# Second layer of a four-layer image model: patch stores and reloads moved between stages, third window size folded on 128 partitions

## What was changed

The output block's SyncE now stores all three sizes and loads only the first size's `u` between the second and the third store; the other two reloads are issued in the windows block. Semaphores `pat_stored` outlive the first block. The cut of the third size goes to ScalarE (five of nine rows) and GpSimd (four), none to VectorE. GpSimd makes the nine diagonal matrices `dw`. The second size's sum comes after the first pair of groups. The third size comes back on 128 partitions: the upper six window rows on 64 of them, the lower six on the other 64, in runs of 72 elements. All its adds are on VectorE. The lower half is copied by ScalarE into the lower partitions of x's second plane, and the weights for those channels are repeated there, so that the projection sums the halves.

```diff
@@ mamba_output_and_cut, SyncE
-            for j in range(2):
+            for j in range(3):
+                if j == 2:
+                    hold(sp, s["sp_go"], pat_stored[0], 16)
+                    for h in range(2):
+                        sp.dma_start(u[0][64 * h:64 * h + 64, :, :], two_halves(pat_d, 0, h)).then_inc(u_loaded[0], 16)
                 hold(sp, s["sp_go"], s[f"cut{j}"], SIDE[j])
-                sp.dma_start(pat_d[j].rearrange("(c f) -> c f", c=CB), flat[j]).then_inc(s[f"st{j}"], 16)
-
-            for j in range(2):
-                hold(sp, s["sp_go"], s[f"st{j}"], 16)
-                for h in range(2):
-                    sp.dma_start(u[j][64 * h:64 * h + 64, :, :], two_halves(pat_d, j, h)).then_inc(u_loaded[j], 16)
+                sp.dma_start(pat_d[j].rearrange("(c f) -> c f", c=CB), flat[j]).then_inc(pat_stored[j], 16)
@@ ScalarE, GpSimd, VectorE
-            cutting(lambda o, i: act.activation(o, i, ACT.Copy), 2, range(4, 7))
+            cutting(lambda o, i: act.activation(o, i, ACT.Copy), 2, range(0, 5))
-            cutting(lambda o, i: pool.tensor_scalar(o, i, 1.0, 0.0, ALU.mult, ALU.add), 2, range(7, SIDE[2]))
+            cutting(lambda o, i: pool.tensor_scalar(o, i, 1.0, 0.0, ALU.mult, ALU.add), 2, range(5, SIDE[2]))
-            cutting(dve.tensor_copy, 2, range(4))
@@ windows_attend_and_fold, SyncE
-            sp.dma_start(pat_d[2].rearrange("(c f) -> c f", c=CB), flat[2]).then_inc(s["cut"], 16)
-            hold(sp, s["sp_go"], s["cut"], 16)
-            for h in range(2):
-                sp.dma_start(u[2][64 * h:64 * h + 64, :, :], two_halves(pat_d, 2, h)).then_inc(u_loaded[2], 16)
+            for j in (1, 2):
+                hold(sp, s["sp_go"], pat_stored[j], 16)
+                for h in range(2):
+                    sp.dma_start(u[j][64 * h:64 * h + 64, :, :], two_halves(pat_d, j, h)).then_inc(u_loaded[j], 16)
...
-                c = slice(q * PIECE_C, (q + 1) * PIECE_C)
-                sp.dma_start(flat[2][c, :], att_d[2].rearrange("(c f) -> c f", c=CB)[c, :]).then_inc(s["flat2"], 16)
+                by_rows = att_d[2].rearrange("(c a r) -> c a r", c=CB, a=AREA[2])[q * PIECE_C:(q + 1) * PIECE_C]
+                half = n2 * n2 // 2
+                for p in range(2):
+                    to = parts[CB * p + q * PIECE_C:CB * p + (q + 1) * PIECE_C, 0:AREA[2] * half]
+                    sp.dma_start(to.rearrange("c (a r) -> c a r", r=half), by_rows[:, :, p * half:(p + 1) * half]
+                                 ).then_inc(s["flat2"], 16)
@@ GpSimd
+            for t in range(9):
+                pool.tensor_scalar(dw[:, t, :], ident[:, :], wp[:, t:t + 1], None, ALU.mult).then_inc(s["dw"], 1)
...
-            fold_part(pool, 1, (0,), s["add3"])
@@ ScalarE
+            act.wait_ge(s["half"], 4)
+            act.activation(x[CB:, 1, SEAM * IMG:], fold[CB:, :], ACT.Copy).then_inc(s["x_lower"], 1)
@@ VectorE
-            for t in range(9):
-                dve.tensor_scalar(dw[:, t, :], ident[:, :], wp[:, t:t + 1], None, ALU.mult).then_inc(s["dw"], 1)
+            def add_windows():
+                for q, (c0, c1) in enumerate(((0, st2), (st2, k2))):
+                    for i in range(k2):
+                        a = q * k2 + i
+                        im = bass.AP(fold.tensor, fold.offset + i * IMG + c0,
+                                     [fold.ap[0], [st2 * IMG, n2 // 2], [1, c1 - c0], [st2, n2]])
+                        fl = bass.AP(parts.tensor, parts.offset + (i * k2 + c0) * (n2 * n2 // 2),
+                                     [parts.ap[0], [n2, n2 // 2], [n2 * n2 // 2, c1 - c0], [1, n2]])
...
+                        dve.tensor_tensor(im, im, fl, ALU.add).then_inc(s["add2"], 1)
+            def halve():
...
+                to = x[0:CB, 1, 0:ROWS * IMG]
+                dve.tensor_tensor(to, to, fold[0:CB, :], ALU.add).then_inc(s["x_upper"], 1)
             sum_windows(0)
-            sum_windows(1)
             for first in range(0, NGR, 2):
                 if first == NG[0] + 2:
                     sum_windows(2)
                 scale_and_taps(first)
+                if first == 0:
+                    sum_windows(1)
-            fold_part(dve, 0, (0, 1), s["add2"])
-            finish_part(0)
-            fold_part(dve, 1, (1,), s["add3"])
-            finish_part(1)
+            dve.wait_ge(s["flat2"], 2 * 16 * PIECES)
+            add_windows()
+            halve()
@@ TensorE
-                pe.wait_ge(s["x_done"], 1 if n // 2 < BEFORE_SEAM else 2)
+                if n == 0:
+                    pe.wait_ge(s["x_upper"], 1)
+                if n // 2 == BEFORE_SEAM and n % 2 == 0:
+                    pe.wait_ge(s["x_lower"], 1)
@@ weights
+        load(self.w3[CB:, 1, 0:C], v["w3t"][2 * CB:3 * CB, :])
```

More of the change, by code:

```diff
@@ L935, in two_halves, with mamba_output_and_cut @@
     return dram[j].rearrange("(w h c p) -> h c w p", h=2, w=HW[j], c=CB)[h, :, w0:w1]
-def mamba_output_and_cut(nc, sem, x_in, x, kept, ahead, y_d, y_stored, gate_d, flat, u, u_loaded, pat_d):
+def mamba_output_and_cut(nc, sem, x_in, x, kept, ahead, y_d, y_stored, gate_d, flat, u, u_loaded, pat_d, pat_stored):
     with ExitStack() as ctx:
@@ L953, in mamba_output_and_cut @@
         s = {k: sem("c_" + k) for k in ("x0", "x1", "x2", "x3", "f0", "f1", "f2", "r0", "r1", "g0", "g1", "both", "gated",
-                                        "mm", "out", "mm_c", "conv", "cut0", "cut1", "cut2", "st0", "st1",
+                                        "mm", "out", "mm_c", "conv", "cut0", "cut1", "cut2",
                                         "padded", "sp_go", "pool_go")}
@@ L1082, in mamba_output_and_cut, with windows_attend_and_fold @@
     nc.all_engine_barrier()
-def windows_attend_and_fold(nc, sem, x, kept, ahead, flat, u, u_loaded, pat_d, att_d):
+def windows_attend_and_fold(nc, sem, x, kept, ahead, flat, parts, u, u_loaded, pat_d, pat_stored, att_d):
     with ExitStack() as ctx:
@@ L1124, in windows_attend_and_fold @@
         gain = [sb(f"gain{j}", [128, HW[j]]) for j in range(3)]
-        fold = sb("fold", [CB, 2, (SEAM + OVER) * IMG])
+        ROWS = SEAM + OVER
+        fold = sb("fold", [128, ROWS * IMG])[:, :]
         first_1 = ahead.room[:, 0:L]
@@ L1132, in windows_attend_and_fold @@
         s = {k: sem("e_" + k) for k in (
-            "cut", "dw", "total", "se1", "mean", "se2", "hidden", "se3", "gain", "mm_y", "mm", "scaled", "tapped", "att",
-            "st0", "st1", "st2", "flat0", "flat1", "flat2", "clear", "add0", "add1", "add2", "add3", "seam", "half", "x_done",
+            "dw", "total", "se1", "mean", "se2", "hidden", "se3", "gain", "mm_y", "mm", "scaled", "tapped", "att",
+            "st0", "st1", "st2", "flat0", "flat1", "flat2", "clear", "add0", "add1", "add2", "half", "x_upper", "x_lower",
             "mm_first", "first", "mm_x", "out", "sp_go", "pe_go")}
@@ L1190, in _ @@
                 hold(sp, s["sp_go"], s["st2"], 32 * (q + 1))
-                c = slice(q * PIECE_C, (q + 1) * PIECE_C)
-                sp.dma_start(flat[2][c, :], att_d[2].rearrange("(c f) -> c f", c=CB)[c, :]).then_inc(s["flat2"], 16)
+                by_rows = att_d[2].rearrange("(c a r) -> c a r", c=CB, a=AREA[2])[q * PIECE_C:(q + 1) * PIECE_C]
[4 more added lines that the diff above has]
+                                 ).then_inc(s["flat2"], 16)
         @block.gpsimd
         def _(pool):
-            pool.memset(fold[:, :, :], 0.0).then_inc(s["clear"], 1)
+            for t in range(9):
+                pool.tensor_scalar(dw[:, t, :], ident[:, :], wp[:, t:t + 1], None, ALU.mult).then_inc(s["dw"], 1)
+            pool.memset(fold[:, :], 0.0).then_inc(s["clear"], 1)
+            pool.wait_ge(s["clear"], 1)
             for j in range(2):
@@ L1203, in _ @@
                     pool.tensor_tensor(im, im, fl, ALU.add).then_inc(s[f"add{j}"], 1)
-            pool.wait_ge(s["clear"], 1)
-            pool.wait_ge(s["flat2"], 16 * PIECES)
-            fold_part(pool, 1, (0,), s["add3"])
         @block.scalar
@@ L1273, in scale_and_taps @@
                                              grouped(scaled, n, NSC), ALU.add, ALU.add).then_inc(s["att"], 1)
[L1275 to L1283, removed]
-                    dve.tensor_scalar(v, v, 0.5, None, ALU.mult).then_inc(s["half"], 1)
-                    dve.wait_ge(s["half"], 2 * part + i + 1)
-                to = x[0:CB, 1, part * SEAM * IMG:(part * SEAM + rows) * IMG]
-                dve.tensor_tensor(to, to, fold[:, part, 0:rows * IMG], ALU.add).then_inc(s["x_done"], 1)
+            def add_windows():
[6 more added lines that the diff above has]
+                                     [parts.ap[0], [n2, n2 // 2], [n2 * n2 // 2, c1 - c0], [1, n2]])
+                        if i == st2 or (i == 0 and a):
+                            dve.wait_ge(s["add2"], a)
+                        dve.tensor_tensor(im, im, fl, ALU.add).then_inc(s["add2"], 1)
+                dve.wait_ge(s["add2"], 2 * k2)
@@ new lines, in halve @@
+            def halve():
```

(31 more changed lines are left out.)

## The computation

```python
xc = _conv1x1(x, w1, b1)
for nw in WINDOWS:                       # 4, 8, 12
    s = H // nw                          # 16, 8, 5
    k = s + H % nw                       # 16, 8, 9
    hi = (jnp.arange(nw) * s)[:, None] + jnp.arange(k)[None, :]
    patches = xc[:, :, hi][..., hi]
    u3 = patches.transpose(0, 1, 3, 5, 2, 4).reshape(N, C * k * k, nw * nw)
    u4 = u3.reshape(-1, C, k, k)
    a = _se(_conv1x1(u4, w2, b2), wse1, wse2) + _dwconv3x3(u4, wpos, bpos)
    a3 = a.reshape(N, C * k * k, nw * nw)
    p = a3.reshape(N, C, k, k, nw, nw).transpose(0, 1, 4, 2, 5, 3)
    folded = jnp.zeros((N, C, H, W), xc.dtype).at[:, :, hidx, widx].add(p)
    cnt = jnp.zeros((H, W), xc.dtype).at[hidx, widx].add(jnp.ones((nw, k, nw, k), xc.dtype))
    out_list.append(folded / cnt[None, None, :, :])
out = _conv1x1(jnp.concatenate(out_list, axis=1) + x, w3, b3)
```

## The kernel as it stood

| | us |
| --- | --- |
| timed runs | 2398.6, 2340.6 (median 2369.6) |
| the profiled execution's own time | 2301.5 |
| its span | 2299.5 on the slowest core, 2282.5 to 2299.5 over eight |
| granted clock | 0.935 to 0.939 |
| last copy of the cut ends | about 1496.7 |
| windows block's first instructions | 1505.2 |
| last attended result, first half of the projection starts | 1627.5 |
| third size complete in `flat` | about 1656.5 |
| gated layer's first instructions | about 1703.4 |

### One profiled run, no edit

How to read it: one execution, slowest core, us unless ns; L and a number is a source line. 1 busy time by engine, 2 the same in 40 slices (tenths; PEclk the granted TensorE clock), 3 DMA queues, 4 the chain that set the end, 5 groups by cost and what they waited for, 6 DMA issues and landing times. The chain is left out here.

```text
span 2299.5 us, 30848 instructions; the slowest of 8 cores (2282.5 to 2299.5 us)
## 1 busy us (share of the span) xinstructions
PE 1819.4 (79%) x11638; PEld 1003.5 (44%) x11638; DVE 1771.3 (77%) x1353; ACT 1147.0 (50%) x1984; POOL 1301.2 (57%) x633
## 2 busy tenths in 40 slices
PE   7897436888788788888887875667468999989998
PEld 3332123444444444444454441134223333368886
DVE  1798437899999999999999993669476767344666
ACT  3575344565757576665748440200103666635554
POOL 0242128899999999999999980005100112234563
PEclk9898758999999999999999997879879999989999
DMA  2368994361725354361727208494500000000000
GB/s 61 89 221 241 253 180 107 80 191 40 220 56 155 106 126 144 82 186 47 214 56 196 61 10 264 152 190 77 65 0 1 1 2 2 1 1 4 8 8 11
DMA packets 115778, 224.82 MB, mean 98 GB/s; under 512 B 44952, under 2 KB 51664, under 8 KB 115248
## 3 DMA queue, kind: packets, MB, share of 16 engines
q1 hardware_dynamic: 115632, 222.85, 37.3%
HBM read 151.81 MB, written 71.00 MB: 97 GB/s over the span
## 5 line engine op out<-in xcount | busy, mean ns | idle before, releaser
L714 POOL TENSOR_TENSOR b_hid<-b_hid,b_c_row 128x1024 f32<-128x1024 f32 x240 | 565.9, 2364 | 66.5 <-ACT b_carry L767 44.6
L860 PE MATMUL b_p_op<-b_diag_b,b_dtx_t 128*128 128x128 f32 x3072 | 398.1, 283 | 166.0 <-DVE b_hid L821 157.7
L860 PEld LDWEIGHTS b_p_op<-b_diag_b,b_dtx_t 128*128 128x128 f32 x3072 | 363.3, 194 | 331.0 <-DVE b_hid L821 184.0
L704 POOL TENSOR_TENSOR b_inp<-ahead_room,b_b_row 128x1024 f32<-128x1024 f32 x192 | 454.2, 2366 | 10.1 <-DMA b_b_row<-row_scratch 10.1
L899 PE MATMUL b_p_y<-b_hid,kept_ident 64*64 64x512 f32 x3072 | 374.9, 599 | 7.8 <-POOL b_hid L714 6.9
L821 DVE TENSOR_TENSOR_SCAN b_hid<-b_decay,b_carry,b_p_op 128x1024 f32<-128x1024 f32 x144 | 335.9, 2332 | 3.1 <-PE b_p_op L860 1.5
L821 DVE TENSOR_TENSOR_SCAN b_hid<-b_p_op,b_carry,b_inp 128x1024 f32<-128x1024 f32 x144 | 336.3, 2335 | 0.0
L767 ACT ACTIVATE b_carry<-b_hid 128x1 f32<-128x1 f32 x384 | 76.2, 199 | 339.7 <-DVE b_hid L821 336.0
L1612 DVE TENSOR_REDUCE g_part_max<-g_p_x 128x1 f32<-128x1024 f32 x128 | 153.6, 1216 | 87.2 <-PE g_p_x L1723 87.2
L763 ACT ACTIVATE b_decay<-ahead_room,ahead_a_neg 128x1024 f32<-128x1024 f32 x192 | 217.8, 1134 | 0.0
L763 ACT ACTIVATE b_p_op<-ahead_room,ahead_a_neg 128x1024 f32<-128x1024 f32 x192 | 211.8, 1103 | 0.2 <-issue 0.2
(11 more groups left out here) (216 smaller groups left out, 2634.6 us busy)
## 6 DMA issues: line engine op xcount, KB each, us to landing
b_c_row<-row_scratch SPq DMA_DIRECT2D x80, 512.0 KB, 16.7
b_b_row<-row_scratch SPq DMA_DIRECT2D x64, 512.0 KB, 17.0
xs_scratch<-a_xs SPq DMA_DIRECT2D x16, 768.0 KB, 7.0
dt_scratch<-a_dt SPq DMA_DIRECT2D x16, 768.0 KB, 7.5
dtx_scratch<-a_dtx SPq DMA_DIRECT2D x16, 768.0 KB, 6.7
ahead_room<-dt_scratch SPq DMA_DIRECT2D x24, 512.0 KB, 3.8
ahead_room<-dtx_scratch SPq DMA_DIRECT2D x24, 512.0 KB, 4.3
ahead_room<-xs_scratch SPq DMA_DIRECT2D x24, 512.0 KB
```

The source lines that it names most:

```text
L704: pool.tensor_tensor(inp[:, turn % NI, :], dtx[:, g % 2, :], b_row[:, i, :], ALU.mult).then_inc(s["input_pool"], 1)
L714: pool.tensor_tensor(h, h, c_row[:, i, :], ALU.mult).then_inc(s["product_pool"], 1)
L860: mm = pe.matmul(p_op[:, u % NS, block_of(b)], dtx_t[:, g % 2, block_of(b)], diag_b[:, k, block_of(b)], start=True, stop=True)
```

## Timing with the edit

The edit hardly moved the run time (-0.32%).

| | kernel before | changed kernel |
| --- | --- | --- |
| timed, median | 2305.3 us (42 runs) | 2298.6 us (43 runs) |
| ratio, 95% interval | | 0.9968 [0.9954, 0.9982] |
| span of the profiled execution, slowest core | 2299.5 us | 2294.8 us |

The change makes the kernel faster by 0.3%, about 7 us (2305.3 times 0.0032), with an interval from 4 to 11 us. Some executions of both kernels run at a lower granted clock on one die and take up to 5% longer, and the two timed runs known before the prediction were of that kind, so the ratio leaves such runs out.

A forecast was written before the change was run, and what follows sets the result against it. It took the second layer's chain between barriers as bounding: minus 5, plus 3, minus 12 is minus 14 us of 2301.5 (0.6%). It predicted 2322 us, range 2276 to 2375, the range set mostly by the timed runs' spread.

The forecast's parts named there:

- the fold: Third size's adds to the stage's last output: 46 us becomes 34 on 128 partitions without GpSimd, minus 12 us.
- the way back: Third size's last store and reload: the reload, about 9 us, now lands in 288-byte runs; allowed plus 3 us.
- the way in: Output stage's end to VectorE's first sum: earlier end, matrices on GpSimd; 6 us gained less about 1, minus 5 us.
- the level: Whole kernel's time: 2322 us predicted, with profiled 2301.5 and timed runs of 2340.6 and 2398.6 before the change.
- the hold on the next store: Third size's pieces: slow 288-byte reloads hold back the next store, part of the slower case adding 32 us.
- the moved second sum: Second size's sum, now between two pairs of groups: costs about 1 us of the 6 us gained on the way in.
- The chance of 0.30 for a gain over 2%: Whole kernel: faster by over 2% at 0.30, against 0.66 for within 2% and 0.04 for slower by over 2%.
- The strongest way to a slower kernel: Third size's reload: 288-byte runs take 25 us per piece instead of 9, adding 32 us, ending at 2316.

## Review

### Why the prediction was partly right, and what gave the gain back

The main cause of the measured outcome, a gain of 7 us: the fold of the third size on 128 partitions shortened the way from its first add to the last output from 45.9 to 34.5 us, and 6 us of those 11.4 were given back by the reload onto 128 partitions, whose runs of 288 bytes made the piecewise stores and reloads slower. The new order of stores and reloads and the matrices made on GpSimd brought 1.8 us instead of the 5 expected, because the new division of the copies that cut the image delayed the very first store. The kernel went from 2305.3 to 2298.6 us, ratio 0.9968 [0.9954, 0.9982]. The prediction failed in three steps: two terms of its sum were mis-sized, the way back (plus 3 us, measured 6.0) and the way in (minus 5, measured minus 1.8), and the level on which it put the sum was wrong. The third term, the fold, was right.

**The fold, forecast -12 us, measured -11.4: right.** The forecast was 12.2 us for the 18 adds on 128 partitions without GpSimd, about 5 for halving and adding to x, and 17 for the projections behind that; on the slowest core these took 12.1, 4.9 and 17.2 us. It took the wide adds at 0.75 us each, where they had taken 1.5 in the kernel before, beside GpSimd's adds. A run that only moved GpSimd's nine adds to VectorE, on 64 partitions as before, took the same 45.9 us from first add to last output, with 24.1 us of adds on VectorE. So GpSimd's help had been worth nothing, and dropping it gained nothing by itself. The gain is that both halves go through one set of instructions: a wide add without GpSimd took 0.73 us on 64 partitions and on 128 (13.1 us for 18 of them, and 6.6 us for 9).

**The way back, forecast +3 us, measured +6.0: the direction was right, the size was not.** The plus 3 was an allowance from no row, and the hold on the next store stood only in the way to a slower kernel, not in the sum. The reload itself grew little: from its issue to the first add it took 10.4 us instead of 9.1, by the means over the cores. The rest is in the rounds of the pieces, where each piece waits for the one before. The last store began 4.0 us later after the first projection matmul (7.9 us instead of 3.9), and its reload followed 0.8 us later behind it (17.8 instead of 17.0). With nearly twice the packets for about the same 8 MB on one core, stores that were not touched took 13.5 us to land instead of 10.0 (12.3 instead of 10.6 by the medians over the cores), and SyncE needed 6.1 us instead of 1.35 to issue the last one. Putting only the short runs into the kernel before lengthened the stretch from the first projection matmul to the first fold add from 30.3 to 35.4 us and made the kernel slower by 0.4% (1.0038 [1.0021, 1.0056]). Taking only the short runs out of the changed kernel, same bytes and partitions, brought the stretch from 36.3 to 29.3 us and the ratio to 0.9935 [0.9899, 0.9972]; that kernel does not sort the window rows, so its values of the third size are not the reference's. The Trainium skill's page "DMA: Bandwidth & Descriptors" puts the least transfer for full rate at 512 bytes (section Specifications). The traces agree for runs of 288 bytes, in the sense that the queue's share of the 16 engines rose from 53% to 71% on one core for nearly the same bytes.

**The way in, forecast -5 us, measured -1.8: the missed step is the copies.** The forecast counted the earlier end of the output block and the diagonal matrices, and put nothing for the new division of the copies, as if the store of the first size would be issued when it was before. GpSimd got four rows of the third size's copies instead of two, and VectorE's sixteen copies of the first size went from 9.4 to 14.1 us, so the first store of the cut image left 4.4 us later after the first copy and VectorE waited for its reload. With the old division put back alone, the first store left 9.5 us after the first copy instead of 14.2, and the projection began 6.3 us sooner than in the kernel before (142.9 against 149.2), close to the 5 forecast, which was 6 less 1 for the moved second sum. With no copy at all on GpSimd the sixteen copies took 4.8 us, although ScalarE worked beside them for 22 us, so the other engine that counts is GpSimd. The prediction had read the same clash from the fold's wide adds and did not carry it 180 us back to the copies.

The Trainium skill's page "SBUF — State Buffer" says of VectorE and GpSimd that their shared port pair is "an exclusive lock, not a bandwidth split" (section "SBUF: two separate sides"). The copies agree with that in size, nearly: 4.8 us alone, 9.4 beside 5.3 us of GpSimd, 14.1 beside 10.5, where the plain sums are 10.1 and 15.3.

**The time, forecast 2322 us, measured 2298.6 against 2305.3: the level was wrong.** The time lay inside the range of 2276 to 2375, but the figure of 2322 would have been a slower kernel beside the 2305.3 measured for the kernel before. It was placed between the profiled execution's 2301.5 and the two timed runs of 2340.6 and 2398.6, which were not typical of this kernel. Set against their median of 2369.6 it stood for a gain of 2%, while the sum by mechanism was 14 us or 0.6% and the measured gain 0.3%. The chance of 0.30 for a gain over 2% rested on the same spread and had no mechanism behind it. The better step was to take the profiled execution as the level and subtract the sum, about 2287 us, 11 us below the measured time; 7 of these are the mis-sized terms.

The strongest way to a slower kernel, short runs taking 25 us per piece, did not happen: its mechanism was there, at 6 us in place of 32.

What stays open: with the old division of the copies alone the traces show 13.7 us less than in the kernel before, while the timed ratio of 0.9961 [0.9946, 0.9976] stands for 9 us (5.5 to 12.4), so the 6.6 us against the changed kernel are shown by the traces and not by the times. With the long runs as well the ratio was 0.9912 [0.9883, 0.9942], and the last output came 16 us sooner than in the changed kernel, where the two edits singly made 4.7 and 6.6; where the other 5 come from is not shown. And with all copies off GpSimd the four cores of one die lost the head start of 9 us in the pieces, for a reason that no run here isolates.

### What to carry to other kernels

A layout that spreads work over all partitions is paid for where the data is brought into it: price the runs of the transfer, and price them on the transfers issued beside and behind, not only on the one that changed. Copies and adds given to GpSimd while VectorE works in the same memory are not free help: here the copies stretched VectorE's by nearly as long as GpSimd ran (9.3 us for 10.5), and the adds by half of that (7.2 us for 13.9). Copies on ScalarE did not stretch them, but giving ScalarE all nine rows did not make the kernel faster than the old division (0.9975 against 0.9961), so an earlier first store is not yet a faster kernel. Where a program's timed runs scatter, the level of the profiled execution is the better start for a forecast, as here (2301.5 against a measured median of 2305.3), and the scatter goes into the range.

### What was not expected of the hardware

VectorE gets few copies through while GpSimd copies. The copies of the changed kernel in stretches of 4 us (start and end, the stretch, VectorE's busy time with the count of copies, TensorE's granted clock, DMA share, GB/s):

```profile
1481.60:1485.60 4.00, 4.00 (x3) 1.00 0.00 0
1485.60:1489.60 4.00, 4.00 (x2) 0.50 0.00 0
1489.60:1493.60 4.00, 4.00 (x7) 0.50 0.00 0
1493.60:1497.60 4.00, 3.97 (x12) 0.50 0.31 66
```

GpSimd's four rows run until 1492.3. In the first two stretches two or three copies of 64x256 pass, and VectorE is counted as busy for the whole time; in the last one, without GpSimd, it is twelve, some of them already of twice the size. A busy share of 100% says nothing of this; the mean duration of one instruction does, beside that of the same shape where GpSimd is idle (961 ns against 366).

The time that SyncE needs to issue a transfer is not fixed either: the same two stores took 1.3 to 1.4 us to issue over the eight cores of the kernel before, with long reload runs ahead of them, 1.4 to 2.0 us in the changed kernel with long runs, and 5.5 to 7.5 us in the two kernels with runs of 288 bytes ahead of them.
